# Slot table, split first stores and ScalarE sums in a fused attention and feed-forward kernel

## What was changed

Some jobs stand in other slots of the table. In the setup, four sums of absolute values go from VectorE to ScalarE, the sums of Wv and of the other weights come out of one matmul instead of two, some filler matmuls go, and the stores of the first Q and K are each cut into the part of the first quad and the rest, with the first quad's stack loaded behind its own parts.

```diff
@@ PLAN @@
-    "OT": (1, 9, 17, 25, 33, 41, 49, 56),
+    "OT": (1, 9, 17, 24, 33, 41, 49, 56),
-    "max_rows": (3, 12, 19, 28, 35, 43, 51, 59),
-    "copy_o": (7, 15, 23, 32, 39, 47, 55, 63),
-    "X1T": (5, 9),
+    "max_rows": (3, 12, 20, 29, 35, 43, 51, 60),
+    "copy_o": (7, 15, 23, 32, 39, 48, 55, 63),
+    "X1T": (4, 9),
-    "xh_low": (7, 11),
+    "xh_low": (8, 11),
-    "V": (26, 31),
-    "v": (27, 34),
+    "V": (25, 31),
+    "v": (28, 34),
-    "X2T": (30, 30),
-    "x2_high": (31, 31),
-    "x2_low": (32, 32),
-    "A": (35, 39, 45, 49, 53, 55),
-    "tanh": (36, 40, 46, 50, 54, 56),
-    "gate_a": (37, 41, 47, 51, 55, 57),
+    "X2T": (29, 31),
+    "x2_high": (31, 32),
+    "x2_low": (31, 33),
+    "A": (35, 39, 45, 47, 54, 55),
+    "tanh": (36, 40, 46, 48, 55, 56),
+    "gate_a": (37, 41, 47, 49, 56, 57),
-    "gate_b": (38, 44, 48, 52, 56, 62),
+    "gate_b": (38, 44, 48, 52, 57, 62),
-    "g_low": (39, 45, 49, 53, 57, 63),
-    "DN": (1, 5, 7, 25),
+    "g_low": (39, 44, 49, 53, 57, 63),
+    "DN": (1, 5, 7, 26),
-    "stats1": (0, 0, 1, 1),
+    "stats1": (0, 0, 0, 1),
-    "norm1": (3,),
+    "norm1": (1,),
-    "mean2": (27,),
+    "mean2": (26,),
-    "rope": (16, 16, 16, 16, 16, 16, 26, 26, 26, 26, 32, 32, 32, 32, 37, 37),
+    "rope": (18, 18, 18, 18, 18, 18, 24, 24, 24, 24, 32, 32, 32, 32, 35, 35),
...
@@ @@
             def load_x(b, dst, done):
                 sp.dma_start(dst[:, :, :], x_v[b]).then_inc(done, 16)
-            def write_part(side, part):
+            def write_part(side, part, begin=0, end=P, written=scr_written):
                 rows = scratch[side].rearrange("h (f c a) t -> (h f) c (a t)", c=BLOCK // 2, a=2)
                 first, step, count = (Q_BLOCKS, K_BLOCKS)[side][part]
-                src = parts[:, side, part].rearrange("p a t -> p (a t)")
-                sp.dma_start(rows[:, first:first + step * (count - 1) + 1:step],
-                             src.unsqueeze(1).to_broadcast([P, count, 2 * T])).then_inc(scr_written, 16)
+                src = parts[begin:end, side, part].rearrange("p a t -> p (a t)")
+                sp.dma_start(rows[begin:end, first:first + step * (count - 1) + 1:step],
+                             src.unsqueeze(1).to_broadcast([end - begin, count, 2 * T])).then_inc(written, 16)
             def write_parts(side, b):
...
@@ @@
             def load_stack(b, q):
-                if q == 0:
+                if b == 0 and q == 0:
+                    sp.wait_ge(first_written, 64)
+                elif q == (b == 0):
                     sp.wait_ge(scr_written, 64 * b + 64)
                 if q == QUADS - 1:
                     wait(sp, st_ready, 128 * b)
...
@@ @@
                 sp.dma_start(spare, pads[side:side + 1].to_broadcast([2 * H, HD // 2, (BLOCK - SHIFT_ROW) * T])
                              ).then_inc(ld_w["pads"], 16)
-            for done, value, side, part in ((cast_done, 2, 0, 0), (cast_done, 4, 1, 0), (first_rope, 14, 0, 1),
-                                            (first_rope, 16, 1, 1)):
-                sp.wait_ge(done, value)
-                write_part(side, part)
+            quad = 4 * HD // 2
+            sp.wait_ge(cast_done, 2)
+            write_part(0, 0, 0, quad, first_written)
+            write_part(0, 0, quad)
+            sp.wait_ge(cast_done, 4)
+            write_part(1, 0, 0, quad, first_written)
+            sp.wait_ge(first_rope, 14)
+            write_part(0, 1, 0, quad, first_written)
+            sp.wait_ge(first_rope, 16)
+            write_part(1, 1, 0, quad, first_written)
+            write_part(1, 0, quad)
+            write_part(0, 1, quad)
+            write_part(1, 1, quad)
             sp.wait_ge(ld_w["pads"], 32)
             for q in range(QUADS):
                 load_stack(0, q)
...
@@ @@
             keep_busy(36)
             pe.wait_ge(wv_summed, 1)
-            pe.matmul(o_bank[:, 3:4], ones[:, :], abs_sums[:, 3:4], start=True, stop=True).then_inc(scale_ready, 1)
+            pe.wait_ge(abs_done, 5)
+            pe.matmul(o_bank[:, 0:5], ones[:, :], abs_sums[:, 0:5], start=True, stop=True).then_inc(scale_ready, 1)
             pe.wait_ge(vo_unit, 1)
-            keep_busy(6)
+            pe.wait_ge(setup, 1)
+            keep_busy(5)
             pe.wait_ge(vo_split, 2)
             for h in range(2):
                 dense("V", h, 0)
-            pe.wait_ge(abs_done, 5)
-            pe.matmul(o_bank[:, 0:5], ones[:, :], abs_sums[:, 0:5], start=True, stop=True).then_inc(scale_ready, 1)
             for m in range(2):
                 scores(0, 0, m)
-            pe.wait_ge(setup, 1)
-            pe.wait_ge(vo_unit, 3)
-            keep_busy(13)
+            keep_busy(6)
             for u in range(2, AHEAD):
                 scores(0, u // 8, u % 8)
                 if u == SLOTS + 2:
...
@@ @@
                         for n in on("g_high", t, i):
                             g_high(i - 1, n)
+            absolute = attn[:, :, :].rearrange("p n e -> p (n e)").bitcast(BF16)
+
+            def sum_absolute(weights, n, done):
+                rows, size = weights.shape
+                act.wait_ge(abs_done, done)
+                act.activation(absolute[0:rows, 0:size], weights, ACT.Abs, accum_out=abs_sums[0:rows, n:n + 1]).then_inc(abs_done, 1)
+
             act.wait_ge(ld_w["qk"], 16)
             act.activation(raw[:, 0:EC, :], wqk_raw.rearrange("p c j m -> p c (j m)"), ACT.Abs).then_inc(qk_abs, 1)
             for c in range(EC):
...
@@ @@
             act.wait_ge(consts, 6)
             for n in range(CASTS):
                 cast_part(0, n)
+                if n == 1:
+                    act.wait_ge(ld_w["w13"], 32)
+                    for w in range(2):
+                        sum_absolute(w13_raw[:, w].rearrange("p c h -> p (c h)"), w, w + 1)
+            act.wait_ge(ld_w["w2"], 16)
+            sum_absolute(w2_raw.rearrange("p m e -> p (m e)"), 2, 3)
+            act.wait_ge(wo_scaled, 2)
+            sum_absolute(wo_raw.rearrange("p c e -> p (c e)"), 4, 4)
             act.wait_ge(exp_scaled, 1)
             exp_unit = act.alloc_register("exp_unit")
             act.reg_load(exp_unit, exp_scale[0:1, 0:1].bitcast(mybir.dt.int32))
...
@@ VectorE @@
-            dve.wait_ge(ld_w["w13"], 32)
-            dve.wait_ge(abs_done, 1)
-            for w in range(2):
-                dve.tensor_reduce(abs_sums[:, w:w + 1], w13_raw[:, w].rearrange("p c h -> p (c h)"), AX.X, ALU.add,
-                                  apply_absolute_value=True).then_inc(abs_done, 1)
-
...
-            dve.tensor_reduce(abs_sums[:, 3:4], wv_raw.rearrange("p c e -> p (c e)"), AX.X, ALU.add,
-                              apply_absolute_value=True).then_inc(wv_summed, 1)
-            dve.wait_ge(scale_ready, 1)
-            dve.tensor_scalar(unscale[:, 0:1], o_bank[:, 3:4], 1.0 / HALF_SUM, FLOOR, ALU.mult, ALU.max).then_inc(vo_unit, 1)
-            dve.wait_ge(vo_unit, 1)
-            dve.reciprocal(upscale[:, 0:1], unscale[:, 0:1]).then_inc(vo_unit, 1)
-            dve.wait_ge(vo_unit, 2)
-            split_high(wv_raw, wv_parts[:, 0], 0, vo_split)
-            dve.wait_ge(vo_split, 1)
-            split_low(wv_raw, wv_parts[:, 0], wv_parts[:, 1], 0, vo_split)
-            dve.wait_ge(wo_scaled, 2)
-            dve.tensor_reduce(abs_sums[:, 4:5], wo_raw.rearrange("p c e -> p (c e)"), AX.X, ALU.add,
-                              apply_absolute_value=True).then_inc(abs_done, 1)
-            dve.wait_ge(ld_w["w2"], 16)
-            dve.tensor_reduce(abs_sums[0:HB, 2:3], w2_raw.rearrange("p m e -> p (m e)"), AX.X, ALU.add,
-                              apply_absolute_value=True).then_inc(abs_done, 1)
+            dve.tensor_reduce(abs_sums[:, 3:4], wv_raw.rearrange("p c e -> p (c e)"), AX.X, ALU.add,
+                              apply_absolute_value=True).then_inc(wv_summed, 1)
-            dve.wait_ge(scale_ready, 2)
-            dve.tensor_scalar(unscale[:, 1:2], o_bank[:, 4:5], 1.0 / HALF_SUM, FLOOR, ALU.mult, ALU.max).then_inc(vo_unit, 1)
+            dve.wait_ge(scale_ready, 1)
+            dve.tensor_scalar(unscale[:, 0:2], o_bank[:, 3:5], 1.0 / HALF_SUM, FLOOR, ALU.mult, ALU.max).then_inc(vo_unit, 1)
-            dve.wait_ge(vo_unit, 3)
-            dve.reciprocal(upscale[:, 1:2], unscale[:, 1:2]).then_inc(vo_unit, 1)
+            dve.wait_ge(vo_unit, 1)
+            dve.reciprocal(upscale[:, 0:2], unscale[:, 0:2]).then_inc(vo_unit, 1)
+            dve.wait_ge(vo_unit, 2)
+            split_high(wv_raw, wv_parts[:, 0], 0, vo_split)
-            dve.wait_ge(vo_unit, 4)
+            dve.wait_ge(vo_split, 1)
+            split_low(wv_raw, wv_parts[:, 0], wv_parts[:, 1], 0, vo_split)
```

More of the change, by code:

```diff
@@ L298, in build @@
         scr_written = sem("scr_written")
+        first_written = sem("first_written")
         stack_loaded = [sem(f"stack_loaded{q}") for q in range(QUADS)]
@@ L790, in cast_part @@
                     wait(act, scr_written, 64 * b)
+                    if b == 1:
```

(1 more changed line is left out.)

## What the kernel has to compute

```python
x = L0_attn_x                                   # (8, 512, 256)
x = x + _L0_attn_ref(_layernorm(x), Wq, Wk, Wv, Wo, lambdas, gamma)
x = x + _L0_ffn_ref(_layernorm(x), w1, w3, w2)
...
# attention: q, k rotated; o1, o2 = softmax(q1 k1 / sqrt 8) v, softmax(q2 k2 / sqrt 8) v
# attn = o1 - lam * o2; rms over the 16 values of a head; * gamma * (1 - LAMBDA_INIT); @ Wo.T
# ternary_quant(w): s = mean(|w|); q = clip(round(w / s), -1, 1) * s
# feed-forward: silu(x @ w1q.T) * (x @ w3q.T) @ w2q.T
```

## Baseline

| what | value |
|---|---|
| median of 3 runs | 912.11 us (909.58 to 913.51) |
| profiled execution | 911.23 us, span 909.3 us |
| busy share of the span | PE 93%, DVE 90%, ACT 78%, POOL 72% |
| from 400 to 500 us | PE 95.97, DVE 95.13, ACT 85.65, POOL 78.08 us busy, clock 1.00 |
| from 30 to 70 us | PE 7.88, 9.18, 8.69, 8.17 us busy of each 10; granted clock 1.00, 1.00, 0.66, 1.00 |

### One profiled run, no edit

The page is one execution under the profiler, slowest core; times in us unless marked ns, Lnnn a source line. Parts: engine busy times, 40 slices in busy tenths (PEclk is TensorE's granted clock), DMA queues, the critical chain, the costliest instruction groups (busy, mean ns, idle before and its releaser), DMA issues.

```text
span 909.3 us, 18033 instructions
## 1 busy us (share of the span) xinstructions
PE 846.5 (93%) x6106; PEld 314.4 (35%) x6106; DVE 818.6 (90%) x1487; ACT 711.4 (78%) x1443; POOL 652.6 (72%) x1292
## 2 busy tenths in 40 slices
PE   5989888899999999999999999999999999999998
PEld 2423222233333432343333422343333432332355
DVE  6988898999999999999999999999998999999455
ACT  2118898789888898789878898788988898878943
POOL 1379786688687886788687886788687886636643
PEclk9989999999999999999999999999999999999999
DMA  6500121102220122102220121102220120100010
GB/s 211 163 24 2 36 86 62 30 2 74 68 71 2 60 94 57 27 2 94 71 72 1 60 94 48 37 2 83 83 71 2 60 94 25 37 2 25 1 48 23
DMA packets 43501, 47.91 MB, mean 53 GB/s; under 512 B 5990, under 2 KB 35986, under 8 KB 43410
## 3 DMA queue, kind: packets, MB, share of 16 engines
q1 hardware_dynamic: 43410, 46.76, 16.3%
HBM read 29.45 MB, written 17.30 MB: 51 GB/s over the span
## 4 chain that ended last, share of the span: by engine, by line
PE 57%; ACT 18%; DVE 15%; issue 5%; DMA 2%; POOL 2%; SPq 1%; DVEq 0%; POOLq 0%
PE o_bank L572 16%; ACT probs L739 12%; PE bank L558 9%; DVE row_max L887 9%; PE bank L630 8%; PE bank L578 5%; PE bank L548 5%; PE bank L590 4%; PE bank L639 3%; PE bank L617 2%; PE o_bank L659 2%; DVE stats L903 1%; ACT o_sb L768 1%; ACT x_res L809 1%; PE bank L597 1%
## 5 line engine op out<-in xcount | busy, mean ns | idle before, releaser
L887 DVE TENSOR_REDUCE row_max<-bank 128x1 f32<-128x512 f32 x1024 | 640.1, 682 | 37.6 <-PE bank L558 36.2
L739 ACT ACTIVATE probs<-bank 128x512 f32<-128x512 f32 x1024 | 555.2, 603 | 96.5 <-PE bank L548 91.5
L572 PE MATMUL o_bank<-probs,v_sb 128*17 128x512 f32 x2016 | 265.3, 598 | 1.4 <-ACT o_sb L768 1.4
L548 PE MATMUL bank<-q_stack,k_stack 32*128 32x512 f16 x1024 | 232.2, 384 | 19.2 <-ACT probs L739 10.9
L558 PE MATMUL bank<-k_stack,q_stack 32*128 32x512 f16 x1024 | 209.2, 386 | 16.4 <-DVE row_max L887 5.2
L558 PEld LDWEIGHTS bank<-k_stack,q_stack 32*128 32x128 f16 x1024 | 51.8, 91 | 279.6 <-ACT probs L739 114.0
L1249 POOL TENSOR_TENSOR o_rms<-o_ms,minus_half 128x8 f32<-128x8 f32 x62 | 103.2, 1664 | 4.8
L630 PE MATMUL bank<-x2T,t 128*114 128x512 f16 x384 | 99.1, 388 | 2.1
L548 PEld LDWEIGHTS bank<-q_stack,k_stack 32*128 32x128 f16 x1024 | 60.8, 90 | 71.0 <-ACT probs L739 38.4
L1267 POOL TENSOR_TENSOR gT<-x1n,gT 114x512 f16<-114x512 f32 x48 | 55.5, 1162 | 14.3 <-ACT gT L814 14.3
L630 PEld LDWEIGHTS bank<-x2T,t 128*114 128x114 f16 x384 | 43.8, 130 | 41.5 <-ACT probs L739 8.7
(11 more groups left out here) (155 smaller groups left out, 1010.4 us busy)
## 6 DMA issues: line engine op xcount, KB each, us to landing
q_stack<-stack_q SPq DMA_DIRECT2D x64, 128.0 KB, 2.2
k_stack<-stack_k SPq DMA_DIRECT2D x64, 128.0 KB, 2.4
x_pre<-in_x SPq DMA_DIRECT2D x8, 512.0 KB, 4.0
stack_q<-parts SPq DMA_DIRECT2D x8, 512.0 KB, 2.8
stack_k<-parts SPq DMA_DIRECT2D x8, 512.0 KB, 3.2
x_res<-in_x SPq DMA_DIRECT2D x8, 512.0 KB, 4.1
out<-x SPq DMA_DIRECT2D x7, 512.0 KB, 4.1
stack_q<-parts SPq DMA_DIRECT2D x8, 256.0 KB, 3.5
```

What stands on the lines that cost most here:

```text
L548: pe.matmul(bank[:, :], k_stack[rows, q, chunk * P:chunk * P + P], q_stack[rows, q, :], start=True, stop=True).then_inc(st_ready, 1)
L572: mm = pe.matmul(sums[32 * slot:32 * slot + VD + 1, :], v_sb[:, b % 2, c, head, :], probs[:, q % 2, c, slot, :], start=(c == 0), stop=(c = ...
L739: act.activation(probs[:, q % 2, chunk, 2 * pair + j, :], job_bank("ST", 16 * q + n, b)[:, :], ACT.Exp, scale=exp_unit).then_inc(exp_done, 1)
L887: dve.tensor_reduce(row_max[:, q % 2, m // 2, max_slot(m, j):max_slot(m, j) + 1], job_bank("S", 16 * q + 2 * m + j, b)[:, :], AX.X, ALU.ma ...
```

## Forecast, written ahead of the run

In the steady part TensorE (95.97 of 100 us) and VectorE (95.13) were taken as nearly full, leaving at most about four us an iteration; 912.1 - 1.5 (setup) - 4 (seven iterations at 0.6) gave 906.6 us, between 899.5 and 913.

## Measured

Change in run time: +1.3%.

| | before | after |
|---|---|---|
| median | 911.88 us (909.58 to 913.51, 4 runs) | 922.67 us (920.76 to 930.86, 4 runs) |
| ratio to before | 1 | 1.0127, 95% interval 1.0097 to 1.0158 |
| profiled execution | 911.23 us, span 909.3, mean granted clock 0.994 | 924.0 us, span 922.0, mean granted clock 0.976 |

The ratio is taken over the single runs and is not the quotient of the two medians, which is 1.0118.

What follows compares the result with a forecast made beforehand.

Steps and rivals of the forecast that it cites:

- the 5.5 us that it counted as gains: Whole kernel: about 1.5 us less in the setup, and net 0.6 us in each of seven iterations, about 4 us.
- Setup, 1.5 us less: Setup: first score pair 0.6 us earlier by its stack's load, and VectorE's 0.76 us wait removed; about 1.5 us less.
- The 3.06 us: Setup: cost of the sums taken off VectorE, mostly hidden because the first rotation's third product waits for ScalarE's copy.
- the wait of 0.76 us in the maxima: Setup: VectorE's wait at 40.40 us, which fewer filler matmuls were to remove.
- V one slot earlier and its copy one later, 0.6 us in each iteration: Iteration: ScalarE's 1.3 us wait for V's matmuls goes; half is counted, 0.6 us, as the chain runs over ScalarE there.
- The wait of 1.3 us: Iteration: ScalarE's wait each time for V's matmuls, claimed to go with V earlier and its copy later.
- The second norm's copies apart, 0.2 us: Iteration: two copies of the second norm's transposes, 0.88 us of chain, no longer back to back; 0.2 us gained.
- First norm's transposes earlier, 0.2 us lost: Iteration: transposes move one slot up from 474.25 us, where the norm is estimated barely done; 0.2 us lost.
- The other moves I take as nothing.: Iteration: all other moved entries of the table, counted as no gain or loss.
- The strongest way to the slower side: Seven iterations: late transposes hold TensorE about 1 us each, new bank order adds the same; about 918 us; slower given 12%.

## Review

### Why the prediction was wrong

It forecast 906.6 us, between 899.5 and 913 us; 922.67 us was measured. Two steps failed: it put at nothing every moved entry of the table that it did not price, and one of these, with the banks derived from the moves, made the loss; and the 5.5 us that it counted as gains did not come.

The main cause of the measured outcome is one entry of the table, which no step of the sum priced: the copy of the last quad's maxima went from slot 59 to 60, so that the shift rows and, behind them in SyncE's order, a stack and the load of the next x went out later (the copy started 1.13 us after its transpose instead of 0.26 us). VectorE then waited for x at the head of six iterations, 3.5 us in all. With this entry alone put back the kernel took 915.67 us, 1.0065 times the time of before (1.0035 to 1.0094), and not 1.0127.

The second cause is the order of the PSUM banks where one iteration meets the next, recomputed from the moved slots: a score tile waited for the second exponential of slot 63 instead of the first, 1.68 us in one piece where there had been two waits of 0.58 and 0.54 us. It shows only once the load is in time: with the bank order alone put back the kernel still took 922.3 us, 1.0113 (1.0061 to 1.0165). With both undone it took 912.95 us, a ratio of 1.0015 (0.9985 to 1.0045).

The waits themselves are small; most of the price goes with TensorE's clock. In the traces an iteration of the changed kernel is 103.3 us long at full clock and about 104.8 us with a short dip, against 102.96 us before, and one iteration in which the clock stayed at 0.50 for about 15 us, and below 1.00 for some 20 us, was 9.2 us longer. So the waits at full clock, 0.34 us for each of six iterations, make an estimated 2 us of the 12.7 us between the two profiled executions. That the rest is the clock rests on these rows and on the kernel before with only two banks exchanged. It took 911.5 and 911.2 us in the two executions whose mean clock was 0.994, no more than the kernel before at that clock (910.21 to 911.63 us), and over all runs it was 1.0056 times slower. No run held the clock and left the waits, so this part is argued and not shown. Nor is it shown what sets a dip off. With the changed table on the old setup TensorE idled as much ahead of 160 us, and the clock stayed at 1.00 there; yet that kernel's ratio is 1.0109.

Point by point:

- *Setup, 1.5 us less.* The rotation was indeed bound by ScalarE's copies and gained 0.2 us at most. The 3.06 us were two of the four sums that moved; the other two, 1.74 and 0.68 us, stood ahead of the first scores, which waited for the stack's load anyway. The first scores came at 37.10 us and not earlier than 36.74 us. The load of the first quad's K stack was issued at 32.53 us instead of 33.76, but the scores began 4.57 us behind it instead of 2.98. The stores of the rest were in flight then, and the transfer engines were busy for a share of 0.79 of the 5 us from 30 us instead of 0.54; that this is why was not tried by a run. Fewer filler matmuls did remove the wait of 0.76 us in the maxima. With the new setup alone the first iteration began only 0.34 us earlier, and the ratio was 1.0023 (0.9992 to 1.0054): no gain. The lead of 2 us in the changed kernel came mostly from the table, which gave 1.41 us on the old setup. It was lost inside the first iteration: TensorE caught up with the second sequence's stack, waited 1.78 us for it at 130 us (0.64 us before), and its clock fell to 0.61 in the 5 us from 130 us.
- *V one slot earlier and its copy one later, 0.6 us in each iteration.* The wait of 1.3 us went away, as forecast: the row is absent among the waits of after. The time did not follow. With the load of x issued earlier, the old bank order and this move kept, an iteration is 102.93 us, against 102.96 us. Half of the wait was counted as on the path because ScalarE stands in the chain nearby; the chain showed the wait's neighbours and not what would end the stretch once it was gone. No run moved V alone, so a gain that another move ate up is not excluded.
- *The second norm's copies apart, 0.2 us.* They left the chain and brought nothing that shows in the length of an iteration.
- *First norm's transposes earlier, 0.2 us lost.* They did not find their input late: in the iteration looked at the norm's last product ended at 484.52 us and the transposes began at 484.99 us. A loss of this size is too small to be seen.
- *"The other moves I take as nothing."* This is the step that made the forecast miss to the slower side. Among them was the entry that heads a chain of three transfers, the shift rows, a stack and x; it was worth about 0.6% of the time, and the banks derived from all the moves another 0.5%.
- The strongest way to the slower side was given as waits of 1 us from late transposes and as much from the new bank order in each of seven iterations, at 918 us; as worded the two make 14 us, which on top of 906.6 us is 920.6 us. The bank order was real, worth about 0.5%; the transposes had no part, and neither the load nor the clock was named.

The Trainium skill's page "TensorE: Matmul & The Clock Gate", section "A second HAM failure mode: psum-queue depth-cycling", describes a kernel in which TensorE idles briefly between groups of matmuls while it cycles through PSUM banks, often enough for its clock to swing between half and full. The kernel before with two banks exchanged agrees at one head: TensorE was busy 2.39 of 4 us at a clock of 1.00, and in the next 4 us the clock was 0.61. A head of the changed kernel with 2.71 of 4 us busy was followed by no fall.

Still open: in the kernel with both faults undone the clock still fell in the first two iterations in the profiled execution (mean 0.983), and its runs spread from 907.03 to 917.7 us. In the profiled execution of the kernel before, the clock stayed at 1.00 from 130 to 150 us. It fell there with the new setup alone (to 0.69 in 4 us) and with the new table alone (to 0.55). Each of these is one execution, and which part of the setup or of the table does it was not tried.

### What to carry to other kernels

When a table of slots is changed, price each moved entry by what stands behind it in every queue, the DMA issuer's above all: a job of 0.25 us can head a chain whose last transfer had hardly 0.4 us of slack, an estimate from rows of before (the load issued at 461.83 us took some 4.0 us and was read at 466.21 us). Look at what is derived from the table too, here the order of banks where one iteration meets the next. And where the traces show TensorE's granted clock falling, weigh an added idle time by the dip that may follow, some 1.5 us for a short one here and 9 us for a long one, and not only by its own length. Read the mean granted clock beside each time before comparing kernels.

### What the runs showed that was not expected

- A wait longer by 0.49 us at each head (1.03 instead of 0.54), from two exchanged banks, made the kernel 0.56% slower (4.9 us), while executions with few dips showed next to nothing of it.
- Two faults at the same place do not add: with the load late, repairing the banks gave 1.0113 against 1.0127, inside the intervals; with the load early it gave 0.999 against 1.0066.
- Two executions with nearly the same idle times of TensorE ahead of 160 us went apart by 6 us in one iteration: with the whole change the clock was at 0.50 for about 15 us and the iteration took 110.69 us, with the table alone the clock stayed at 1.00 there and it took 104.50 us.
- Where executions differ in time, the mean granted clock goes with it. The four runs of the changed kernel had 0.983, 0.983, 0.976 and 0.969, and took 920.76, 921.34, 924.0 and 930.86 us.
